# Paged attention between LoRA layers: the K pages are stored turned and loaded by sixteen dynamic transfers a pair

**Profiler page.** How to read it: one execution, slowest core, us unless ns; L and a number is a source line. 1 busy time by engine, 2 the same in 40 slices (tenths; PEclk the granted TensorE clock), 3 DMA queues, 4 the chain that set the end, 5 groups by cost and what they waited for, 6 DMA issues and landing times. The chain is left out here.

```text
span 1328.2 us, 28325 instructions
## 1 busy us (share of the span) xinstructions
PE 1259.1 (95%) x7408; PEld 1090.6 (82%) x7408; DVE 1007.1 (76%) x2280; ACT 769.1 (58%) x2027; POOL 850.8 (64%) x1093
## 2 busy tenths in 40 slices
PE   2889599999999999999999999999999999999979
PEld 2777488888888888888888888888888888888757
DVE  6844377888888888888888888888888888887623
ACT  3225366666666666666666666666666666666512
POOL 3532376666777777777677677777777777677531
PEclk9889799999999999999999999999999999999989
DMA  5124323322222222223222222322222332222001
GB/s 207 44 65 149 128 82 90 92 86 75 88 87 87 91 91 91 81 87 90 91 86 77 86 87 87 91 91 90 84 86 89 91 91 82 76 87 72 20 21 56
DMA packets 50506, 114.59 MB, mean 86 GB/s; under 512 B 8680, under 2 KB 18800, under 8 KB 50480
## 3 DMA queue, kind: packets, MB, share of 16 engines
q1 hardware_dynamic: 35088, 75.55, 16.9%
q0 software_dynamic: 12624, 34.10, 9.9%
q10 hardware_dynamic: 2768, 4.62, 1.0%
HBM read 107.94 MB, written 6.30 MB: 86 GB/s over the span
## 5 line engine op out<-in xcount | busy, mean ns | idle before, releaser
L596 POOL DMA_INDIRECT KV<-in_kv_cache,rows x256 | 253.5, 990 | 112.5 <-issue 62.1
L1105 ACT ACTIVATE PH<-PP 128x512 fp32r<-128x512 f32 x320 | 190.5, 596 | 208.8 <-PE MA L72 111.8
L1023 POOL TENSOR_SCALAR S<-S,rinv 128x640 f32<-128x640 f32 x256 | 206.0, 805 | 133.4 <-DVE rinv L1217 131.9
L1202 DVE CUSTOM_DVE_ANT_0 S<-SP,mask 128x640 f32<-128x640 f32 x256 | 209.7, 819 | 44.4 <-PE SP L72 32.3
L1096 ACT ACTIVATE S<-S,nbias,rstd 128x640 f32<-128x640 f32 x256 | 234.8, 917 | 4.8 <-DVE nbias L1211 4.8
L1221 DVE TENSOR_TENSOR PL<-PP,PH 128x512 fp32r<-128x512 f32 x320 | 218.1, 682 | 20.5 <-ACT PH L1105 13.7
L1360 PEld LDWEIGHTS PP<-ident,S 128*128 128x128 f32 x1280 | 155.6, 141 | 37.1 <-DVE PL L1221 1.8
L1360 PE MATMUL PP<-ident,S 128*128 128x128 f32 x1280 | 181.4, 272 | 2.0 <-DVE PL L1221 1.1
L70 PE MATMUL SP<-KTP,QTP 128*128 128x320 f32 x512 | 169.6, 331 | 2.7 <-DVE mx L1202 1.9
L70 PE MATMUL SP<-WH,X 128*128 (+1 forms) x352 | 152.3, 433 | 8.1 <-DMA X<-x_parts 8.0
L1211 DVE SCALAR_TENSOR_TENSOR nbias<-mx,rstd 128x1 f32<-128x1 f32 x256 | 157.7, 616 | 2.5
(11 more groups left out here) (194 smaller groups left out, 2919.3 us busy)
## 6 DMA issues: line engine op xcount, KB each, us to landing
X<-x_parts SPq DMA_DIRECT2D x64, 512.0 KB, 4.0
Wraw<-in_W SPq DMA_DIRECT2D x69, 320.0 KB, 3.3
mask<-mask_rows SPq DMA_DIRECT2D x64, 128.0 KB, 3.3
KV<-in_kv_cache,rows POOLq DMA_INDIRECT x256
x_parts<-KTP SPq DMA_DIRECT2D x8, 512.0 KB, 3.3
S<-in_xT ACTq DMA_DIRECT2D x8, 256.0 KB, 2.9
resid<-in_x ACTq DMA_DIRECT2D x1, 2048.0 KB, 9.8
out<-S SPq DMA_DIRECT2D x8, 256.0 KB, 2.0
```

The source lines that it names most:

```text
L596: pool.indirect_dma_start(v["KV"][:, half, t, :], None, v["kv_cache"], bass.IndirectOffsetOnAxis(ap=v["rows"][:, half, t:t + 1], axis=0))\
L1023: pool.tensor_scalar(S[:, j.half, h, :], S[:, j.half, h, :], rinv[:, j.half, h:h + 1], 1.0, ALU.mult, ALU.mult).then_inc(probs, 1)
L1105: act.activation(P_parts(t)[0], pT_banks[t % 2], ACT.Copy).then_inc(p_high, 1)
L1202: dve.tensor_tensor_reduce(out=halves(S[:, j.half, h, :]), in0=halves(score_bank)[:, :, 0:NK // 2], in1=halves(mask[:, j.half, :]), scale=1.0,
```

**Old kernel.**

| | before |
|---|---|
| median time of 2 runs | 1331.18 us |
| profiled execution, its own time | 1330.01 us |
| its span | 1328.2 us |
| TensorE matmuls busy | 1259.1 us (95%) |
| VectorE busy | 1007.1 us (76%) |
| GpSimd busy | 850.8 us (64%) |
| ScalarE busy | 769.1 us (58%) |
| DMA, mean over the span | 86 GB/s, 50506 packets, 114.59 MB |
| granted TensorE clock, 150 to 1250 us | 1.00 of full speed |
| TensorE busy, 150 to 1250 us | 1091.24 of 1100 us |

**Computes.**

```python
B, T, DM = 8, 128, 512;  HQ, HK, D = 32, 8, 128;  PAGES, PSIZE, NPP = 64, 32, 16
q = rope(rmsnorm(x @ Wq.T, q_w));  k = rope(rmsnorm(x @ Wk.T, k_w));  v = x @ Wv.T
kc = k_cache[block_table].reshape(B, NPP * PSIZE, HK, D)    # 16 pages of 32 keys for each batch
vc = v_cache[block_table].reshape(B, NPP * PSIZE, HK, D)
k_all, v_all = concat(kc, k), concat(vc, v)                 # 512 + 128 keys
scores = where(valid, q @ k_all.T / sqrt(D), -1e30)         # four query heads share a K/V head
x = x + (softmax(scores) @ v_all) @ Wo.T
```

**Change tried.** The host stores the K cache by group and page with the head dimension first ([D, 32 keys] for a page), and the V cache on its own. GpSimd gathers only V rows (128 floats). SyncE reads sixteen page numbers of a pair one by one into a register, and for each issues a transfer of one page, 128 partitions by 32 floats (16 KB), into a K^T buffer in SBUF. The four transposes and the semaphore `kT` go; ScalarE and VectorE split K^T from SBUF in place of PSUM. In a step the page loads of pair i+2 stand between the x load and the mask load. TensorE's transposes of Q no longer wait for the split of K^T.

```diff
+def v_raw(v, half):
+    return v["KV"][:, half, :, :].rearrange("p a b -> p (a b)")[:, 0:KT * D].rearrange("p (t d) -> p t d", t=KT)
+
+def k_raw(v, half):
+    return v["KV"][:, half, :, :].rearrange("p a b -> p (a b)")[:, KT * D:KT * D + L]
+
+def load_k_pages(sp, v, j):
+    for s in range(NPP):
+        page = sp.value_load(v["page_no"][0:1, bass.ds(j.batch * NPP + s, 1)], min_val=0, max_val=PAGES - 1)
+        sp.dma_start(k_raw(v, j.half)[:, s * PSIZE:(s + 1) * PSIZE],
+                     v["k_pages"][bass.ds(j.group * PAGES + page, 1), :, :].rearrange("a d k -> (a d) k"))\
+            .then_inc(v["k_loaded"][j.half], 16)
+
 def gather(pool, v, j, half):
     ...
-        pool.indirect_dma_start(v["KV"][:, half, t, :], None, v["kv_cache"],
+        pool.indirect_dma_start(v_raw(v, half)[:, t, :], None, v["v_cache"],
     ...
+            def load_k(j):
+                sp.wait_ge(kT_split, j.n - 1)
+                load_k_pages(sp, v, j)
+
             def step(i):
                 if 0 <= i.c < N_IT - 1 or not i.fixed:
                     ge(sp, w_split, i.n + 1)
                     load_piece(i.n + AHEAD)
                 if i.at(3).exists and (i.c >= -1 or not i.fixed):
                     load_x(i.at(3))
                 if i.at(2).exists and (i.c >= 0 or not i.fixed):
+                    load_k(i.at(2))
                     load_mask(i.at(2))
     ...
             def gather_kv(j):
-                wait_apart(pool, kT_done, j.n - 1, passed)
                 wait_apart(pool, v_split, j.n - 1, passed)
     ...
             def kT(j):                                   # ScalarE
-                act.wait_ge(kT_done, j.n + 1)
+                act.wait_ge(v["k_loaded"][j.half], 16 * NPP * (j.pair + 1))
                 if j.at(-2).exists:
                     act.wait_ge(scored, REP * (j.n - 1))
-                act.activation(KTP[:, j.half, 0, 0:L], turn_bank, ACT.Copy).then_inc(kT_high, 1)
+                act.activation(KTP[:, j.half, 0, 0:L], k_raw(v, j.half), ACT.Copy).then_inc(kT_high, 1)
     ...
             def kT(j):                                   # VectorE
-                dve.tensor_tensor(KTP[:, j.half, 1, 0:L], turn_bank, f32(KTP[:, j.half, 0, 0:L]), ALU.subtract)\
+                dve.tensor_tensor(KTP[:, j.half, 1, 0:L], k_raw(v, j.half), f32(KTP[:, j.half, 0, 0:L]), ALU.subtract)\
     ...
-            def k_transpose(j):
-                pe.wait_ge(kv_loaded[j.half], 16 * KCT * (j.pair + 1))
+            def q_transpose(j):
+                pe.wait_ge(q_roped, j.n + 1)
                 if j.at(-1).exists:
                     pe.wait_ge(qT_split, j.n)
-                for t in range(KCT):
-                    last = pe.transpose(turn_bank[:, t * P:(t + 1) * P], kv_tile(j)[:, t, 0:D], ident[:, :])
-                last.then_inc(kT_done, 1)
-
-            def q_transpose(j):
-                pe.wait_ge(q_roped, j.n + 1)
-                pe.wait_ge(kT_split, j.n + 1)
                 for h in range(REP):
```

More of the change, by code:

```diff
@@ L77, in f32, with build @@
     return ap.bitcast(FP32)
-def build(nc, x, xT, W, a1, b1, a3, b3, bcat0, bias3, kv_cache, table, q_w, k_w, inv_freq, ids, out):
+def build(nc, x, xT, W, a1, b1, a3, b3, bcat0, bias3, k_pages, v_cache, pages, table, q_w, k_w, inv_freq, ids, out):
     ctx = ExitStack()
@@ L101, in build @@
         rows = sb("rows", [P, 2, KCT], U32)
+        page_no = sb("page_no", [1, B * NPP], I32)
         biasb = sb("biasb", [P, DM])
@@ L161, in build @@
             sem(f"a_{n}") for n in ("rows_copied", "kv_loaded0", "kv_loaded1", "x_stored0", "x_stored1", "mask_stored"))
+        pages_listed = sem("pages_listed")
+        k_loaded = sem("a_k_loaded0"), sem("a_k_loaded1")
         kv_loaded, x_stored = (kv_loaded0, kv_loaded1), (x_stored0, x_stored1)
@@ L248, in _ @@
             sp.wait_ge(ids_in, 16)
+            sp.dma_start(v["page_no"][:, :], v["pages"]).then_inc(v["pages_listed"], 16)
             with sp.Fori(0, B) as b:
@@ L252, in _ @@
                              v["a1"][bass.ds(a, 1), :, :].rearrange("a p n -> p (a n)")).then_inc(v["adapters1_in"], 16)
+            sp.wait_ge(v["pages_listed"], 16)
+            load_k_pages(sp, v, Step(0, 1))
         @block.scalar
@@ L693, in _ @@
                     sp.sem_inc(v["x_stored"][u], 16)
+                load_k_pages(sp, v, Step(0, 0))
                 sp.wait_ge(mask_made, 1)
@@ L913, in attention @@
     names = ("mask_loaded0 mask_loaded1 x_loaded0 x_loaded1 w_loaded w_high w_split v_high v_split q_proj kv_proj "
-             "kT kT_high kT_split q_stats q_mults q_roped var_done rstd_done kv_read k_mults k_roped k_ready "
+             "kT_high kT_split q_stats q_mults q_roped var_done rstd_done kv_read k_mults k_roped k_ready "
              "qT qT_high qT_split knT knT_high knT_split scored masked nbias exps rinv probs pT p_high p_split pv "
@@ L917, in attention @@
     (mask_loaded0, mask_loaded1, x_loaded0, x_loaded1, w_loaded, w_high, w_split, v_high, v_split, q_proj, kv_proj,
-     kT_done, kT_high, kT_split, q_stats, q_mults, q_roped, var_done, rstd_done, kv_read, k_mults, k_roped, k_ready,
+     kT_high, kT_split, q_stats, q_mults, q_roped, var_done, rstd_done, kv_read, k_mults, k_roped, k_ready,
      qT_done, qT_high, qT_split, knT_done, knT_high, knT_split, scored, masked, nbias_done, exp_done, rinv_done, probs,
@@ L931, in attention @@
     SLOTS = 3
-    def kv_tile(j):
-        return KV[:, j.half, :, :]
     def batch_row(j):
@@ L1044, in _ @@
             over_steps(pool, step)
-            pool.wait_ge(kT_done, N_IT - 1)
+            pool.wait_ge(kT_split, N_IT - 1)
             pool.wait_ge(v_split, N_IT - 1)
@@ L1063, in kv @@
                     act.wait_ge(v_split, j.n - 1)
-                act.activation(kv_tile(j)[:, KT - 1, D:2 * D], kv_bank[:, D:2 * D], ACT.Copy)
+                act.activation(v_raw(v, j.half)[:, KT - 1, :], kv_bank[:, D:2 * D], ACT.Copy)
                 act.activation(squares[:, QW:QW + D], kv_bank[:, 0:D], ACT.Square,
@@ L1086, in v_high_part @@
                     act.wait_ge(pv_done, KT * j.n)
-                act.activation(VH[:, :, :], kv_tile(j)[:, :, D:2 * D], ACT.Copy).then_inc(v_high, 1)
+                act.activation(VH[:, :, :], v_raw(v, j.half), ACT.Copy).then_inc(v_high, 1)
             def w_high_part(i, count):
@@ L1232, in v_low_part @@
                 dve.wait_ge(v_high, j.n + 1)
-                dve.tensor_tensor(VL[:, :, :], kv_tile(j)[:, :, D:2 * D], f32(VH[:, :, :]), ALU.subtract)\
+                dve.tensor_tensor(VL[:, :, :], v_raw(v, j.half), f32(VH[:, :, :]), ALU.subtract)\
                     .then_inc(v_split, 1)
@@ L1413, in step @@
                     score(now, 3)
-                if ahead.exists:
-                    k_transpose(ahead)
                 if before.exists:
@@ L1473 @@
         "bias3": np.ascontiguousarray(a["L3_cond_b"]),
-        "kv_cache": np.concatenate([a["L2_cond_k_cache"], a["L2_cond_v_cache"]], -1).transpose(2, 0, 1, 3)
-        .reshape(HK * PAGES * PSIZE, 2 * D),
+        "k_pages": np.ascontiguousarray(a["L2_cond_k_cache"].transpose(2, 0, 3, 1)).reshape(HK * PAGES, D, PSIZE),
+        "v_cache": np.ascontiguousarray(a["L2_cond_v_cache"].transpose(2, 0, 1, 3)).reshape(HK * PAGES * PSIZE, D),
+        "pages": np.ascontiguousarray(a["itok_Bx16_0_63"].reshape(1, B * NPP)),
         "table": np.ascontiguousarray(a["itok_Bx16_0_63"].reshape(B, KCT, P // PSIZE).transpose(2, 0, 1))
```

**Forecast.** The prediction took TensorE to set the pace before (17.16 us a step) and SyncE after; at 24 us a step some 58 steps add about 400 us to 1,331 us, giving 1,730 us, range 1,540 to 1,890.

**After the run.** Change in run time: +26.2%.

| | before | after |
|---|---|---|
| median time | 1331.18 us | 1678.85 us (2 runs, 1675.99 to 1681.71) |
| ratio after / before | | 1.2623, 95% interval 1.2576 to 1.2669 |
| span of the profiled execution | 1328.2 us | 1674.2 us |

A forecast was written before the change was run, and what follows sets the result against it.

The forecast's parts named there:

- SyncE becomes the engine that sets the pace: Attention stage: SyncE needs 22 to 26 us a step, more than TensorE's 17.16; slower by over 2% given 0.93.
- A page costs 1.25 to 1.5 us: SyncE's page loads: number load, bound, address and issue run serially, 1.25 to 1.5 us each; sixteen take 20 to 24 us.
- the rest of the queue: SyncE's old three issues a step with their register work, put at another 1.5 to 2 us beside the pages.
- The step takes SyncE's time: Attention step: with weight piece and mask late behind the pages, its length becomes SyncE's 22 to 26 us.
- At 24 us a step, 6.8 us times some 58 steps adds about 400 us: Attention stage: the excess of SyncE's step over TensorE's 17.16 us, summed over some 58 steps, adds about 400 us.
- The weight piece comes late, and ScalarE and TensorE wait for it: SyncE's queue: the piece behind the pages comes late and stalls both engines; no separate size given.
- The mask, named beside it: SyncE's queue: the mask behind the pages was also to come late, with ScalarE and TensorE waiting; no separate size.
- Removing four transposes gives back 22 to 28 us if nothing else comes in: TensorE: four transposes a step go, 0.35 us, at most 0.4 us; 64 steps give back 22 to 28 us.
- The strongest way to the other side: SyncE's unrolled loads at 0.9 us or less fit the step, leaving 1,305 us; faster by over 2% given 0.03.

**Why the prediction was right in its direction and size, and where it missed.**

The main cause of the measured outcome: SyncE can't do the page loads of a step in the time that TensorE needs for a step. Each page needs its number read into a register and a transfer issued with it, 1.187 us in all, sixteen a step, 19.0 us. With the register reads taken out and all sixteen transfers left, the kernel took 1316.6 us in place of 1678.9. With the page loads put ahead of the load of x, which waits for TensorE, SyncE's queue had no wait and a step was 21.20 us, against 17.43 us in the kernel before: (21.20 - 17.43) x 63 = 238 us of the 346 us that the span grew by are SyncE's bare work beyond the step of the kernel before. Another (22.75 - 21.20) x 63 = 98 us come from the order in the queue, and 10.8 us from the stretch ahead of the first score.

- *SyncE becomes the engine that sets the pace, and its lead of two steps hides latency, not a lack of throughput.* Right. The step rose to 22.75 us, within the 22 to 26 us forecast, and the time of 1678.9 us lies in the range of 1,540 to 1,890 us.
- *A page costs 1.25 to 1.5 us, estimated from an earlier loop of the kernel, which reads an adapter's number and issues a transfer with it, eight times.* Mis-sized, 1.187 us. The lower bound read from that loop, 1.15 us from a load to the end of its issue, was nearer; the addition for more register work (up to 0.35 us) was hardly needed. With 16 x 1.187 us, and 2.2 us for the rest of the queue (21.20 - 19.0; 1.5 to 2 had been estimated), SyncE's own step is 21.2 us, below the range forecast for it.
- *The step takes SyncE's time.* This step failed in part. The step was 1.55 us longer than SyncE's work, as SyncE itself waited: the profile of the kernel after shows 45.7 us of its waits for TensorE between 400 and 1200 us, 1.30 us a step. The weight piece stands behind the pages, and ScalarE and then TensorE wait for it; TensorE's projections come late; SyncE's x load waits for those, and holds up the next pages. With only the order changed, pages ahead of the x load, the kernel took 1578.6 us. With twelve pages in place of sixteen it took 1529.9 us, although SyncE then had work for about 16.6 us a step, and 1322.3 us when the piece was also issued from ScalarE's queue.
- *At 24 us a step, 6.8 us times some 58 steps adds about 400 us.* The sum came within about 3% of the kernel's time, in part by luck, as its errors cancel. The step of SyncE was taken 2.8 us too long (24 against 21.2), and the loop's 1.55 us a step were not seen. Of 64 steps it counted 58 without a reason, where the measured growth of 5.33 us is the mean over all 63 distances between steps, and it had no term for the 10.8 us ahead of the first score.
- *The weight piece comes late, and ScalarE and TensorE wait for it.* Right: the split of the piece waited 351.4 us in total, 9.8 us before. The mask, named beside it, is not seen to be waited for.
- *Removing four transposes gives back 22 to 28 us if nothing else comes in.* Too high. The sum itself gives 64 times 0.35 to 0.4, 22.4 to 25.6 us. With the page numbers not read, SyncE waits for TensorE in every step, and the gain was 12 us of median time (1328.6 to 1316.6 us), 13.7 us of span. By the x issues between 400 and 1200 us the mean step fell from 17.32 to 17.08 us (most steps of the kernel before take either 17.16 or 17.32 us, and the forecast had read one of the shorter). In 43 of the 45 steps it fell by 0.34 us, about as estimated. The other two, some 480 us apart, are long in both kernels and grew from 18.5 to 20.4 us. Over its span TensorE also waited 11.5 us in total for the new K's normalisation, 2.2 us before. What makes these steps long, and what took the rest, wasn't isolated.
- *The strongest way to the other side was a page at 0.9 us or less, with which SyncE would fit into the step.* It did not come to that. The runs with twelve pages in place of sixteen show that even a SyncE with time over would have been slower than before, as long as the piece stood behind the pages.

The Trainium skill, "DMA: Bandwidth & Descriptors", section "Latency and other measured facts", gives `tensor_load` a floor of about 600 ns. The run with sixteen reads and one transfer fits it: 0.67 us from one read to the next, with the register work on the number in it. The load instruction itself shows only 0.26 us of that.

The same page of the Trainium skill says in its section "Specifications" that pieces under 512 bytes are read, modified and written and miss the line rate. By that rule 2,048 pieces of 128 bytes a step would be a rival cause. The run with the page numbers not read kept every piece and took 1316.6 us, so they set nothing here. The Trainium skill's "DMA: Bandwidth & Descriptors" says in its section "Rules for kernel authors" that many small transfers should be merged into a large one, since under 64 KB one pays mostly overhead; these are of 16 KB. Merged into one, with the sixteen numbers still read, they gave 1389.7 us in place of 1678.9, and the overhead that counted was SyncE's time to prepare them (0.53 us each).

Not separated: TensorE's granted clock was 0.89 between 400 and 1200 us, against 1.00 before. It was 0.93 with the pages ahead of the x load, where the step was still exactly SyncE's work, so the clock is a consequence there. In the kernel after it lengthens TensorE's part of the loop: TensorE's busy time there is 658.2 us, 18.7 us a step, against 17.0 us (796.4 us) with the same matmuls at a clock of 1.00 when the numbers were not read. So about 1.7 us of a step go to the slower matmuls, beside 4.0 us of waiting. How much shorter the loop would be without them wasn't tried.

**What to carry to other kernels.**

Count the serial work of an issuing engine (register reads, address work, issues) as work of a step, though a profile shows it as no busy time; here a dynamic transfer whose index must be read first costs 1.19 us, and sixteen of them exceed a 17.3 us step. Then look at what stands behind the long block in the same queue and who waits for it: a transfer with little lead behind it, and a wait for the slowest engine ahead of it, close a loop that makes the step longer than any engine's work. An order without that loop is worth 100 us here at no change in the work. Moving the short-lead transfer to another queue is worth 143 us, of which (21.20 - 20.47) x 63 = 46 us are its own work leaving SyncE.

**What the runs showed of the hardware that was not expected.**

- The many small pieces were cheap. Between the kernel before and the one with the page numbers not read the main queue gained 182,546 - 35,088 = 147,458 packets, and its packets' time rose from 16.9% of 16 x 1328.2 us to 26.5% of 16 x 1314.5 us, 1,982 us over sixteen engines, 13 ns a packet, with the K bytes in it. GpSimd's queue, which had moved those bytes before, gave back 926 us (9.9% to 5.6%). The median landing time of a weight piece was 3.4 us in the kernel after, 3.3 us before.
- A stalled TensorE pays again at the restart. After the 4.93 us of idling a matmul that takes 0.40 us at the median took 0.66 and then twice 0.63 us, and the granted clock from 829.4 to 834.0 us was 0.63, so most of that stretch ran at the lower of its two levels (1.2 in place of 2.4 GHz). It was 1.00 while TensorE worked before the stall, and again in the 10 us behind 834.0 us.
